# Time interpolation of chunks two to four: from one VectorE operation to two ScalarE products and a GpSimd sum

## The edit

In chunks two to four ScalarE writes the second shifted copy, scaled, straight into xint, and GpSimd adds xtmp to it in place; VectorE's operation is dropped there. GpSimd's low part moves to the unit after the one it stood in. The first chunk stays as it was.

```diff
+            def interpolate_sum(j, i):                      # GpSimd
+                n = 3 * j + i
+                eng.wait_ge(S["xi_u"], n + 1)
+                eng.wait_ge(S["xi_v"], n - 2)
+                eng.tensor_tensor(xint[n % 2], xint[n % 2], xtmp, ALU.add).then_inc(S["xi_s"], 1)
...
                 if u < CT * (NCH - 1) and 2 <= c < 5:
-                    interpolate_low(j + 1, c - 2)
+                    interpolate_sum(j + 1, c - 2)
+                if u < CT * (NCH - 1) and 3 <= c < 6:
+                    interpolate_low(j + 1, c - 3)
...
                 eng.activation(xtmp, xtc[:, b, :, 2:CH + 2], ACT.Copy, scale=XS * (1.0 - EPS_RKV[i])).then_inc(S["xi_u"], 1)
+                if j:                                       # ScalarE
+                    eng.wait_ge(S["xi_ready"], n - 1)
+                    eng.activation(xint[n % 2], xtc[:, b, :, 0:CH], ACT.Copy, scale=XS * EPS_RKV[i]).then_inc(S["xi_v"], 1)
...
-                if u < CT * (NCH - 1) and 2 <= c < 5:       # VectorE
-                    interpolate(j + 1, c - 2)
```

More of the change, by code:

```diff
@@ L253, in decoder_layer @@
                      "kq_ps kq_ready m2_ps wvo_copied vb_ps vb_ready xw_scaled xw_hi xw_ready v_ps v_sum v_hi v_even v_odd "
-                     "xi_u xi_s xi_hi xi_ready "
+                     "xi_u xi_v xi_s xi_hi xi_ready "
                      "k_ps kw_ps v_mm r_ps eu_out e_out er_out eu_clip e_clip "
```

## The computation

```python
def _time_interp(x, eps):                       # x: (1, 2048, 256)
    curr = jnp.pad(x, ((0,0),(1,0),(0,0)))[:, :Tn]
    prev = jnp.pad(x, ((0,0),(0,1),(0,0)))[:, 1:]
    return eps * curr + (1.0 - eps) * prev
R = _time_interp(x, EPS_R) @ Wr.T + br          # 1024 channels, 16 heads of 64
K = _time_interp(x, EPS_K) @ Wk.T + bk
V = _time_interp(x, EPS_V) @ Wv.T + bv
e = jnp.exp(jnp.clip(W + K, -20., 10.))
eu = jnp.exp(jnp.clip(U + K, -20., 10.))
A = shift(cumsum(e * V)) + eu * V
B = shift(cumsum(e)) + eu
out = (sigmoid(R) * A / B) @ Wo.T + bo
...                                             # cross-attention, feed-forward
```

## The kernel as it stood

| | before |
|---|---|
| median of 3 runs (lowest, highest) | 656.28 us (656.19, 657.43) |
| profiled execution: its time, its span | 653.89 us, 652.1 us |
| VectorE busy | 510.0 us (78%) |
| TensorE matmul busy | 464.8 us (71%) |
| ScalarE busy | 332.3 us (51%) |
| GpSimd busy | 302.1 us (46%) |
| chain that ended last | VectorE 47%, TensorE 28%, ScalarE 9%, GpSimd 5% |

### One profiled run, no edit

How to read it: one execution, slowest core, us unless ns; L and a number is a source line. 1 busy time by engine, 2 the same in 40 slices (tenths; PEclk the granted TensorE clock), 3 DMA queues, 4 the chain that set the end, 5 groups by cost and what they waited for, 6 DMA issues and landing times.

```text
span 652.1 us, 7637 instructions
## 1 busy us (share of the span) xinstructions
PE 464.8 (71%) x2579; PEld 277.8 (43%) x2579; DVE 510.0 (78%) x1034; ACT 332.3 (51%) x477; POOL 302.1 (46%) x274
## 2 busy tenths in 40 slices
PE   0244898899899897888779989779777945620670
PEld 0242644454455443554446556445543532210560
DVE  0698568998999999999765865975488646999994
ACT  0343456566547543543454744463454646973454
POOL 3213268877859856660413542476522220019420
PEclk9995799999999999899989999899898985955595
DMA  8703100000010000021000000000000000000003
GB/s 290 235 1 118 44 2 0 2 0 1 0 34 2 0 2 0 2 92 37 2 2 0 1 1 1 2 0 1 1 1 1 2 1 1 1 0 0 1 1 130
DMA packets 13292, 16.40 MB, mean 25 GB/s; under 512 B 1728, under 2 KB 11073, under 8 KB 13252
## 3 DMA queue, kind: packets, MB, share of 16 engines
q1 hardware_dynamic: 8630, 12.62, 5.8%
q10 hardware_dynamic: 4622, 3.29, 1.7%
HBM read 13.81 MB, written 2.10 MB: 24 GB/s over the span
## 4 chain that ended last, share of the span: by engine, by line
DVE 47%; PE 28%; ACT 9%; issue 8%; POOL 5%; ACTq 3%; DVEq 0%
PE ps L1205 27%; DVE reg L713 14%; DVE stats L719 3%; DVE reg L1149 3%; DVE reg L710 3%; ACTq L445 3%; DVE reg L900 2%; DVE reg L709 2%; POOL reg L393 2%; DVE reg L1129 2%; DVE xres L710 2%; DVE xres L713 2%; DVE reg L972 2%; ACT xres L693 1%; POOL reg L322 1%
## 5 line engine op out<-in xcount | busy, mean ns | idle before, releaser
L1205 PE MATMUL ps<-reg 128*128 128x512 f16 (+2 forms) x892 | 205.4, 389 | 35.3 <-ACT reg L575 13.4
L1205 PEld LDWEIGHTS ps<-reg 128*128 128x128 f16 (+2 forms) x892 | 114.0, 131 | 123.6 <-ACT reg L575 18.7
L421 POOL TENSOR_TENSOR reg<-reg 128x512 f16<-128x512 f32 x52 | 62.3, 1200 | 139.3 <-ACT reg L605 139.2
L1205 PE MATMUL ps<-vals,reg 128*128 128x257 f16 (+1 forms) x624 | 81.3, 282 | 5.1 <-DVE xres L713 4.5
L1205 PEld LDWEIGHTS ps<-vals,reg 128*128 128x128 f16 (+1 forms) x624 | 61.4, 100 | 23.8 <-issue 5.8
L1205 PE MATMUL ps<-reg,keysT 128*128 128x512 f16 (+1 forms) x260 | 66.5, 389 | 1.3 <-DVE xres L713 1.0
L601 ACT ACTIVATE reg<-ps,reg 128x512 f32<-128x512 f32 x52 | 35.6, 685 | 53.3 <-PE ps L1205 52.9
L437 POOL TENSOR_TENSOR reg<-reg 128x512 f32<-128x512 f32 x17 | 29.9, 1794 | 63.8 <-ACT reg L651 63.8
L900 DVE TENSOR_REDUCE reg<-ps 128x1 f32<-128x512 f32 x64 | 34.2, 569 | 29.1 <-PE ps L1205 28.9
L713 DVE SCALAR_TENSOR_TENSOR reg<-ps,ffc,reg 128x511 f32<-128x511 f32 (+2 forms) x56 | 45.6, 824 | 9.8 <-ACT reg L535 7.1
L713 DVE SCALAR_TENSOR_TENSOR reg<-ps,reg 128x512 f32<-128x512 f32 x64 | 43.3, 678 | 12.0 <-issue 5.9
(11 more groups left out here) (175 smaller groups left out, 800.0 us busy)
## 6 DMA issues: line engine op xcount, KB each, us to landing
xres<-in_x SPq DMA_DIRECT2D x4, 512.0 KB, 5.6
out<-xres SPq DMA_DIRECT2D x4, 512.0 KB, 2.9
reg<-in_xw ACTq DMA_DIRECT2D x1, 1280.0 KB, 21.1
xres<-in_ctx ACTq DMA_DIRECT2D x1, 1152.0 KB
reg<-in_xT SPq DMA_DIRECT2D x2, 514.0 KB, 15.5
reg<-in_xT SPq DMA_DIRECT2D x2, 513.0 KB, 4.6
reg<-in_WrT SPq DMA_DIRECT2D x1, 1024.0 KB, 10.1
reg<-in_WkT SPq DMA_DIRECT2D x1, 1024.0 KB, 13.1
```

The lines of the kernel that those rows point to most:

```text
L421: eng.tensor_tensor(p16[1][:, s], p32[:, s], p16[0][:, s], ALU.subtract).then_inc(S["p_lo"], 1)
L1205: return eng.matmul(out_, lhsT, rhs, start=start, stop=stop, skip_group_check=loose)
```

## On the chip

Run time went up by 0.58%.

| | before | after |
|---|---|---|
| median (lowest, highest), 13 runs each | 656.28 us (653.62, 659.63) | 660.84 us (657.14, 662.93) |
| ratio, 95% interval | | 1.0058 [1.0041, 1.0075] |
| profiled execution: time, span | 653.89, 652.1 us | 657.14, 655.3 us |
| VectorE busy | 510.0 us | 501.4 us |
| ScalarE busy | 332.3 us | 341.9 us |

A forecast was written before the change was run, and what follows sets the result against it. A ring over ScalarE, GpSimd and VectorE was taken to bound the interpolating units; GpSimd about even (6.4 us against 6.7 per chunk), VectorE about 1.2 us sooner per chunk, about 3.5 us in three: 653.0 us, range 647.0 to 660.0.

The forecast's parts named there:

- VectorE's operation is off the path: Units c = 2 to 5, first three chunks: VectorE's dropped interpolation, 9 x 1.22 = 11.0 us, lies behind idle time, not on the ring.
- VectorE starts the next unit about 1.2 us sooner: After the four units of a chunk VectorE has its remaining work done; three chunks give about 3.5 us.
- GpSimd comes out of the four units about even: GpSimd's queue in units c = 2 to 5, per chunk: 6.4 us added against 6.7 given back.
- nine sums added: GpSimd's queue: three new sums per chunk, about 3 x 2.13 = 6.4 us, priced by the remainder of the same width.
- second sums of a unit no longer held up: GpSimd's sums beside VectorE's interpolation fall from 2.09 us to 1.27: 3 x 0.8 = 2.5 us back per chunk.
- waits for the f16 copy that went: GpSimd's waits for ScalarE's copy vanish as the remainder moves one unit later: 4.2 us back per chunk.
- new waits for an exponential: GpSimd waiting for ScalarE's exponential: forecast at 0; a held-up exponential appeared only in the way to the slower side.
- The waits given back are 2.69 and 2 x 0.73 us per chunk: GpSimd's waits for a copy ScalarE makes one unit ahead, 4.2 us per chunk, would go.
- ScalarE's extra passes mostly fit into its idle time: ScalarE, per chunk: three more passes of about 1.05 us, mostly absorbed by idle time.
- The low part one unit later gives time back: GpSimd's remainder one unit later no longer waits for ScalarE's copy: 4.2 us back per chunk.
- The other side: Sums take 2.5 us or waits stay; GpSimd paces one unit, each chunk loses about 1.5 us, 661 us; slower 0.27.

## Afterwards

### Why the prediction was wrong

The main cause: the nine interpolation sums on GpSimd, 2.36 us each, stand in the queue of the engine that paces these units. With the changed kernel's sums done on VectorE instead, everything else alike, the kernel took 656.14 us (0.9974 of the kernel before, whose median beside that run was 657.82 us, against 1.0058 with them on GpSimd): the choice of engine alone is worth 0.84%, 5.5 us. With the changed kernel's sums cut to half their columns, still on GpSimd, it took 653.30 us (0.9931): 9.8 us less of GpSimd's time gave 8.3 us. Before the change GpSimd was no idle engine in these units (c = 2 to 6 of the first three chunks): it was busy for 87% of them and VectorE for 88%, though over the whole span the shares are 46% and 78%. After it GpSimd is at 94%.

Point by point:

- *VectorE's operation is off the path, so its 11 us bring nothing by themselves.* Right but for unit 2, which the next point is about. VectorE's busy time fell by 8.6 us and the kernel got slower. VectorE's wait for GpSimd in unit 4 of chunk two grew from 1.14 us to 3.48, and its idle time ahead of the group of operations with the denominators grew from 12.0 us to 23.5 over the kernel.
- *VectorE starts the next unit about 1.2 us sooner, about 3.5 us in three chunks.* It came in unit 2, which got 1.1 us shorter in every chunk (and stayed within 0.03 us of its old length where only the low part was moved), and did not last: units 4 to 6 of chunk one got longer by 1.3, 1.8 and 1.6 us.
- *GpSimd comes out of the four units about even, 6.4 us added against 6.7 given back per chunk.* This is the step that failed, in three of its terms (the fourth, the second sums, came out better than forecast); all are measured over three chunks:

| term of GpSimd's time, us | forecast | measured | from |
|---|---|---|---|
| nine sums added | +19.2 | +21.2 | 2.36 us each, not the 2.13 of the low part |
| second sums of a unit no longer held up | -7.5 | -8.9 | their busy total, 46.7 before and 37.8 after |
| waits for the f16 copy that went | -12.5 | -8.2 | nine waits before; none left |
| new waits for an exponential | 0 | +2.2 | about 0.73 us in unit 3 of each chunk |
| sum | -0.8 | +6.3 | |

The kernel lost less than these 6.3 us (3.8 by the ratio, 2.9 in units 2 to 6 of the three chunks); where the rest went is not shown.

- *The waits given back are 2.69 and 2 x 0.73 us per chunk.* Chunk two was taken for all three. The nine waits were 0.55, 0.73, 0.73; 2.69, 0.73, 0.73; 0.60, 0.73, 0.73. The long one came once, in the unit that took 9.62 us; chunk two is the one chunk that became faster (36.36 to 35.53 us for units 2 to 6), and the two others lost 2.35 and 1.36 us.
- *ScalarE's extra passes mostly fit into its idle time.* Mostly, but not where it counted: the second product pushes back the exponential that GpSimd's clip needs. With that product left out the changed kernel took 659.79 us (1.0026 of the kernel before), 0.32% or 2.1 us less.
- *The low part one unit later gives time back.* Right in kind: that edit alone made the kernel before faster, 653.41 us (0.9936). So the change holds a gain of 4.2 us. It loses 2.5 us where VectorE's interpolation becomes two products and a sum that is still on VectorE, and 5.5 us by moving that sum to GpSimd: -4.2 + 2.5 + 5.5 = 3.8 us. The 2.5 us are not simply a price of the products: in the traces they come in chunk two alone, mostly from the sum meeting operations of GpSimd at a bad moment (3.12 us for it in place of 1.22).
- *The other side: the sums are dearer and an exponential is held up, GpSimd paces the units, 661 us.* It came so in kind, with 2.36 us for a sum and 0.73 us of waiting for an exponential in each chunk. That the time came to 660.84 us is in part luck: the forecast was a loss of 1.5 us in each chunk, and in the traces chunks one and three lose 2.35 and 1.36 us and chunk two gains 0.83. The prediction had seen the mechanism, gave it too small a chance and left its 661 us outside a range that ended at 660. Its ledger was balanced with rows of one chunk: 6.4 against 6.7 us is no margin when one of the terms (2.69 us) has been seen once.

Of GpSimd's price against VectorE's, the traces have 2.36 us for the sum of 128x1024 and 1.22 us for VectorE's undisturbed sum of the same tensors, a factor of 1.9. The Trainium skill, GPSIMD Engine Reference, section Engine selection, puts two-input elementwise operations at about twice VectorE's time on GpSimd. By that figure the traces agree.

### What to carry to other kernels

Before work is taken off the busiest engine, look at which engine's queue the waits of that stage end on, and take the busy shares of that stage and not of the span: here VectorE was 78% busy and GpSimd 46% over the span, but 88% and 87% in the units that the change touches, and an operation of 1.22 us off the path became one of 2.36 us on it. A change of two parts is worth splitting, as moving the low part alone was a gain of 0.64% that the moved sum buried. And a wait that a forecast wants to win back is to be read in every repetition of the loop, not in one.

### What had not been expected of the hardware

VectorE and GpSimd hold each other up in both directions. Before the change GpSimd's second sum of a unit took 2.09 us, against 1.09 after the change, beside a VectorE operation of 1.22 that had started 0.08 us ahead of it. In the changed kernel with the sum on VectorE, GpSimd's low part started at 152.72 and took its usual 2.13, and VectorE's sum, started at 152.81, took 3.12 instead of 1.22: it ended 1.08 us after the low part did. The kernel before with only the low part moved shows both orders: 3.06 us for the low part in chunk two, behind VectorE's interpolation, and 2.92 us for the interpolation in chunk three, behind the low part:

```profile
203.82 2.14 POOL L322 TENSOR_TENSOR reg<-w1q,reg 128x1024 f16<-128x1024 f32 x1
204.12 2.92 DVE L713 SCALAR_TENSOR_TENSOR reg<-reg 128x1024 f32<-128x1024 f32 x1
```

In these four meetings the second operation ended after the first by its own time less about 0.14 us (0.95 us of 1.09, 1.08 of 1.22, 1.99 of 2.13, 1.08 of 1.22), so next to none of it ran beside the first. The Trainium skill, SBUF — State Buffer, section SBUF: two separate sides, says of the port pair that a VectorE operation with two SBUF inputs and GpSimd share that whichever starts first holds it for the whole instruction while the other fully blocks. To within the 0.14 us the rows agree. In these kernels, then, such a VectorE operation beside GpSimd has no fixed price: 1.22 us when it is first, up to 3.12 when it is second, and a tenth of a microsecond can decide which.
